# Latent attention: down projection folded into the up weights, pooling mask and maximum in one VectorE step, pieces in a new order

### What does this kernel compute?

```python
# pooling: one score per token, softmax under one of three masks, for each sequence
attn_in = jnp.tanh(jnp.einsum('bsd,da->bsa', hidden, W1) + b1)
scores = jnp.einsum('bsa,a->bs', attn_in, v)
masked_scores = jnp.where(mask, scores[:, None, :], NEG_INF)
p = jax.nn.softmax(masked_scores, axis=-1)
pooled = jnp.einsum('bjl,bld->bjd', p, hidden) / cnt[..., None]
# attention, 16 heads of 64, on x = pooled
latent_kv = x @ w_kv_down          # 128 -> 128
kv = latent_kv @ w_kv_up           # 128 -> 2 * 1024
q = (x @ w_q).reshape(Bx, Tx, N_HEAD, HEAD_SIZE)
att = softmax(causal(q k^T * HEAD_SIZE ** -0.5))
x = x + (att @ v).reshape(Bx, Tx, HD) @ w_out
```

### Which lines change?

The down weights are loaded transposed, and the product with the up weights is formed once, so k and v come from the pooled input directly. VectorE adds the pooling mask to the scores in PSUM and takes the maximum in the same instruction (it holds the negated sum, so the exponential has scale -1). The four lists of pieces are laid out anew, `hold` goes from 18 to 12 and `heat` from 40 to 32, and `hold` waits for the folded weights.

```diff
         def pe_heat(e, b, n):
             if b == 0:
+                turn_over(e, 4, n)
+
+        def pe_hold(e, b, n):
+            if b == 0:
+                e.wait_ge(sem("fold"), 4)
                 turn_over(e, 2, n)
 
         def pe_warm(e, b, n):
                 e.wait_ge(sem("v_sb"), 4 * B)
                 turn_over(e, 5, n)
 
+        def folded(c):
+            return (Wk, Wv)[c // 2][:, (c % 2) * 512:(c % 2 + 1) * 512]
+
+        def pe_fold(e, b):
+            if b == 0:
+                e.wait_ge(sem("aw_in"), 80)
+                for c in range(4):
+                    e.matmul(bank(c), Wd_turned, folded(c), start=True, stop=True).then_inc(sem("fold_ps"), 1)
+
+        def act_fold(e, b):
+            if b == 0:
+                for c in range(4):
+                    e.wait_ge(sem("fold_ps"), c + 1)
+                    e.activation(folded(c), bank(c), ACT.Copy).then_inc(sem("fold"), 1)
+
         def pe_x2t(e, b):
             e.wait_ge(sem("mo_acc"), 4 * b + 4)
-            wait(e, sem("x2T"), 3 * b)
+            wait(e, sem("pmx"), b)
...
         def pe_S(e, b):
-            e.wait_ge(sem("x2T"), 3 * b + 2)
+            e.wait_ge(sem("x2T"), 2 * b + 2)
             wait(e, sem("yTe"), 8 * (b - 2) + X2T_AFTER[2] + 1)
             e.matmul(bank(4)[:, S:2 * S], cv[0:32, :], at_[0:32, :], start=True, stop=True).then_inc(sem("x2T_ps"), 1)
 
-        def act_S(e, b):
+        def dve_pmax(e, b):
             e.wait_ge(sem("x2T_ps"), 3 * b + 3)
-            wait(e, sem("pm"), b - 1)
-            e.activation(Sb[b % 2], bank(4)[:, S:2 * S], ACT.Copy).then_inc(sem("x2T"), 1)
-
-        def gp_mask(e, b):
+            e.wait_ge(sem(f"pk{b % 2}"), 16 * (b // 2) + 16)
             wait(e, sem("pPT_ps"), b)
-            e.wait_ge(sem(f"pk{b % 2}"), 16 * (b // 2) + 16)
-            e.wait_ge(sem("x2T"), 3 * b + 3)
-            e.tensor_tensor(pM, fold(chosen[b % 2][:, 0:PAIR], 2), Sb[b % 2].unsqueeze(1).to_broadcast([P, 2, S]), ALU.add
-                            ).then_inc(sem("pm"), 1)
-
-        def dve_pmax(e, b):
-            e.wait_ge(sem("pm"), b + 1)
-            e.tensor_reduce(pmx, pM, AX_X, ALU.max, negate=True).then_inc(sem("pmx"), 1)
+            for jc in range(2):
+                m = e.tensor_tensor_reduce(pM[:, jc, :], bank(4)[:, S:2 * S], chosen[b % 2][:, jc * S:(jc + 1) * S],
+                                           -1.0, 3.0e38, ALU.add, ALU.min, pmx[:, jc:jc + 1])
+            m.then_inc(sem("pmx"), 1)
 
         def act_pexp(e, b):
             e.wait_ge(sem("pmx"), b + 1)
             for jc in range(2):
-                e.activation(pM[:, jc, :], pM[:, jc, :], ACT.Exp, bias=pmx[:, jc:jc + 1],
+                e.activation(pM[:, jc, :], pM[:, jc, :], ACT.Exp, bias=pmx[:, jc:jc + 1], scale=-1.0,
                              accum_out=psm[:, jc:jc + 1]).then_inc(sem("pexp"), 1)
...
-        def pe_lat(e, b):
-            e.wait_ge(sem("pT"), b + 1)
-            if b == 0:
-                e.wait_ge(sem("aw_in"), 80)
-            e.matmul(bank(5, S), Wd, pTb, start=True, stop=True).then_inc(sem("lat_ps"), 1)
-
-        def act_lat(e, b):
-            e.wait_ge(sem("lat_ps"), b + 1)
-            e.activation(latT, bank(5, S), ACT.Copy).then_inc(sem("lat"), 1)
-
         def pe_q(e, b, c):
             if c == 0:
                 e.wait_ge(sem("pT"), b + 1)
+                if b == 0:
+                    e.wait_ge(sem("aw_in"), 80)
             else:
                 e.wait_ge(sem("q_sb"), 4 * b + c)
             if c == 2:
 
         def pe_k(e, b, c):
             if c == 0:
-                e.wait_ge(sem("lat"), b + 1)
+                e.wait_ge(sem("pT"), b + 1)
+                if b == 0:
+                    e.wait_ge(sem("fold"), 4)
             else:
                 e.wait_ge(sem("ka_sb" if c == 2 else "kv_sb"), 2 * b + (c + 1) // 2)
             for i in range(2):
-                m = e.matmul(fold(bank(5), 2)[:, i, :], Wk[:, (2 * c + i) * P:(2 * c + i + 1) * P], latT,
+                m = e.matmul(fold(bank(5), 2)[:, i, :], Wk[:, (2 * c + i) * P:(2 * c + i + 1) * P], pTb,
                              start=True, stop=True)
             m.then_inc(sem("k_ps"), 1)
 
                 e.wait_ge(sem("ka_sb"), 2 * b + 2)
             else:
                 e.wait_ge(sem("v_sb"), 4 * b + c - 1)
-            e.matmul(bank(6 - c % 2), latT[:, (c % 2) * P:(c % 2 + 1) * P], Wv[:, (c // 2) * 512:(c // 2 + 1) * 512],
+            e.matmul(bank(6 - c % 2), pTb[:, (c % 2) * P:(c % 2 + 1) * P], Wv[:, (c // 2) * 512:(c // 2 + 1) * 512],
                      start=True, stop=True).then_inc(sem("v_ps"), 1)
...
             if p - 1 in X2T_AFTER and b + 2 < B:
-                e.wait_ge(sem("x2T"), 3 * b + 7 + X2T_AFTER.index(p - 1))
+                if p - 1 == X2T_AFTER[2]:
+                    e.wait_ge(sem("pmx"), b + 3)
+                else:
+                    e.wait_ge(sem("x2T"), 2 * b + 5 + X2T_AFTER.index(p - 1))
...
 ATT_GP = """
-gather:l1 gather:0 norm:4 norm:5 norm:6 norm:7 norm:n0 mask norm:n1 norm:n2 norm:n3"""
+norm:l7 norm:0 norm:1 norm:2 gather:0 norm:3 norm:4 norm:5 norm:6 gather:1"""
 ATT_PE = """
-score:3 v:l1 turn:0 V:2 turn:1 values:l7 warm:l2 score:4 turn:2 V:3 o2 turn:3 values:0 hold:18 pturn fx score:5 pool turn:4 values:1
-fc score:6 turn:5 lat turn:6 values:2 q:0 turn:7 score:7 k:0 warm:l8 fqturn q:1 fu:0 turn:8 values:3 fu:1 warm:l23 turn:9 score:n0
-heat:40 x2t turn:10 q:2 turn:11 k:1 values:4 turn:12 warm:5 score:n1 q:3 turn:13 at k:2 values:5 warm:3 turn:14 score:n2 fq2turn k:3
-turn:15 S v:0 values:6 fd"""
+score:4 turn:2 o2 hold:12 pturn score:5 turn:3 values:0 fx turn:4 warm:l2 pool score:6 fc turn:5 values:1 turn:6 q:0
+score:7 turn:7 k:0 values:2 warm:l8 turn:8 turn:9 fqturn q:1 fu:0 score:n0 values:3 fu:1 k:1 turn:10 turn:11 fold
+heat:32 x2t q:2 warm:5 turn:12 score:n1 values:4 q:3 k:2 at warm:l23 turn:13 score:n2 values:5 v:0 fq2turn k:3 S
+turn:14 turn:15 score:n3 values:6 v:1 turn:n0 fd values:7 warm:3 turn:n1 V:n2 V:n3"""
 ATT_ACT = """
-prob:6 pexp turned:1 V:3 prob:7 pturned yturned:0 turned:3 prob:8 fx prob:9 yturned:1 prob:10 turned:5 prob:11 lat
-yturned:2 q:0 prob:12 prob:13 fqturned turned:7 q:1 fg:0 yturned:3 fg:1 turned:9 x2t prob:14 prob:15 q:2 turned:11
-yturned:4 k:1 prob:n0 at prob:n1 prob:n2 yturned:5 turned:13 q:3 k:3 S v:0 turned:15 prob:n3 prob:n4 yturned:6 v:1
-V:n2 yturned:7 prob:n5"""
+pexp yturned:l7 v:l1 prob:4 prob:5 turned:1 prob:6 V:2 V:3 prob:7 prob:8 prob:9 pturned yturned:0 fx turned:3
+prob:10 prob:11 turned:5 q:0 prob:12 yturned:1 prob:13 turned:7 yturned:2 fqturned turned:9 q:1 fg:0 fg:1 yturned:3
+prob:14 x2t q:2 k:1 prob:15 yturned:4 turned:11 q:3 prob:n0 at prob:n1 turned:13 yturned:5 prob:n2 fold k:3
+turned:15 prob:n3 v:0 yturned:6"""
 ATT_DVE = """
-pmax inv:2 turned:2 pnorm tt:8 inv:3 tt:9 x3 tt:10 tt:11 turned:4 inv:4 fc pool tt:12 tt:13 fq tt:14 inv:5 turned:6
-k:0 tt:15 turned:8 inv:6 tt:n0 turned:10 fq2:0 tt:n1 fq2:1 turned:12 inv:7 tt:n2 tt:n3 fq2:2 k:2 inv:n0 fq2turned
-tt:n4 tt:n5 turned:14 fo tt:n6 comb inv:n1 tt:n7 turned:n0"""
+tt:7 pnorm tt:8 inv:2 tt:9 turned:2 x3 comb inv:3 tt:10 tt:11 inv:4 pool turned:4 fc tt:12 tt:13 turned:6 fq inv:5
+tt:14 k:0 tt:15 inv:6 turned:8 tt:n0 tt:n1 turned:10 fq2:0 fq2:1 tt:n2 tt:n3 inv:7 fq2:2 turned:12 k:2 tt:n4 inv:n0
+tt:n5 pmax fq2turned turned:14 fo tt:n6 inv:n1 turned:n0"""
...
+        "kv_down": a["L1_attn_w_kv_down"].T,
```

More of the change, by code:

```diff
@@ L219, in program @@
         chosen = [dts[1][:].rearrange("p a b -> p (a b)")[:, 0:PMASK], zs_[1][:, 0:PMASK]]
-        Sb = [zs_[0][:, k * S:(k + 1) * S] for k in range(2)]
         x2T, at_ = zs_[0][:, 2 * S:3 * S], zs_[0][:, 3 * S:4 * S]
@@ L237, in program @@
         Wo = fold(Wo_, 8)
-        Wd, latT, V_, ssum, sinv, snmx, pM_, pPT_ = carve(a_h1, P, S, 2 * HD, 2 * NH, 2 * NH, 2 * NH, PAIR, PAIR)
+        V_, ssum, sinv, snmx, pM_, pPT_ = carve(a_h1, 2 * HD, 2 * NH, 2 * NH, 2 * NH, PAIR, PAIR)
         V, pM, pPT = fold(V_, 2), fold(pM_, 2), fold(pPT_, 2)
@@ L247, in program @@
         idb = idb_.bitcast(BF16)
-        f1raw, f2raw, f1q_, f2q_, fcw, fcb = carve(xs[:, :], FF, FF, FF // 2, FF // 2, P, P)
+        f1raw, f2raw, f1q_, f2q_, fcw, fcb, Wd_turned = carve(xs[:, :], FF, FF, FF // 2, FF // 2, P, P, P)
         f1q, f2q = f1q_.bitcast(BF16), fold(f2q_.bitcast(BF16), FC)
@@ L337, in tail_sync @@
                 elif t == 4 * TRIPLE:
+                    dma(Wd_turned, io["kv_down"], "aw_in")
                     dma(Wk, io["L1_attn_w_kv_up"][:, 0:HD], "aw_in")
@@ L344, in tail_sync @@
             e.wait_ge(sem("mo_dn"), TILES)
-            dma(Wd, io["L1_attn_w_kv_down"], "aw_in")
             e.sem_inc(sem("out"), 16)
@@ L593, in pe_at @@
         def pe_at(e, b):
-            e.wait_ge(sem("x2T"), 3 * b + 1)
+            e.wait_ge(sem("x2T"), 2 * b + 1)
             if b == 0:
@@ L939, in program @@
         PIECES = dict(
-            gp=dict(gather=(4, gp_gather), mask=(2, gp_mask), norm=(0, gp_norm)),
```

(9 more changed lines are left out.)

### Where does the old version spend its time?

One profiled execution on the slowest core, in us unless ns is written; L12 is line 12 of the kernel. 1 busy time (PEld: TensorE's weight loads), 2 busy tenths in 40 slices (PEclk: granted clock), 3 DMA queues, 4 the chain that ended last, 5 costly groups with the idle time before them and its releaser, 6 DMA issues.

```text
span 1399.5 us, 20416 instructions
## 1 busy us (share of the span) xinstructions
PE 1291.2 (92%) x5640; PEld 734.4 (52%) x5649; DVE 1164.3 (83%) x1686; ACT 1009.5 (72%) x2389; POOL 1115.5 (80%) x684
## 2 busy tenths in 40 slices
PE   6598998999989989989999999899999999999997
PEld 2243443343334344334343355699985666666665
DVE  7899999999999999999999989765545567666664
ACT  4778878878878878878877886433327778887773
POOL 7789999999999999999999997044445777776662
PEclk9799999999999999999999999999999999999999
DMA  4644255254164254344335362513220000000000
GB/s 144 271 187 181 117 224 206 81 242 182 62 260 182 87 222 182 121 201 182 151 159 220 149 191 65 151 47 99 63 68 19 10 16 24 13 20 16 9 9 9
DMA packets 48980, 169.29 MB, mean 121 GB/s; under 512 B 15704, under 2 KB 33436, under 8 KB 40716
## 3 DMA queue, kind: packets, MB, share of 16 engines
q1 hardware_dynamic: 46636, 163.78, 30.8%
q0 software_dynamic: 2272, 4.66, 1.5%
HBM read 160.75 MB, written 7.67 MB: 120 GB/s over the span
## 4 chain that ended last, share of the span: by engine, by line
PE 46%; DVE 24%; ACT 14%; issue 12%; DMA 2%; POOL 1%; DVEq 0%; ACTq 0%; POOLq 0%; SPq 0%
DVE h L1246 13%; ACT banks L1211 10%; PE banks L1281 7%; DVE h L1227 5%; PE banks L403 5%; PE banks L741 3%; PE banks L802 3%; PE banks L779 3%; PE banks L412 3%; PE banks L683 2%; PE banks L698 2%; PE banks L718 2%; PE banks L817 2%; PE banks L1298 2%; PE banks L1132 2%
## 5 line engine op out<-in xcount | busy, mean ns | idle before, releaser
L1252 POOL TENSOR_TENSOR h<-h,Cb 128x1024 f32<-128x1024 f32 (+1 forms) x180 | 584.0, 3267 | 26.2 <-DVE h L1246 15.7
L1246 DVE TENSOR_TENSOR_SCAN h<-banks,h 128x1024 f32<-128x1024 f32 x256 | 573.9, 2277 | 16.3 <-ACT banks L1211 15.9
L1211 ACT ACTIVATE banks<-dt,A_cur 128x255 f32<-128x255 f32 x1024 | 422.2, 461 | 87.0 <-DVE h L1246 84.6
L1281 PE MATMUL banks<-h,ident 128*128 128x512 f32 x1024 | 468.9, 598 | 4.4 <-POOL h L1252 2.7
L1281 PEld LDWEIGHTS banks<-h,ident 128*128 128x128 f32 x1024 | 190.5, 190 | 245.9 <-issue 224.3
L1227 DVE TENSOR_TENSOR h<-Bb,banks 128x1024 f32<-128x1024 f32 (+1 forms) x131 | 204.6, 1567 | 3.7 <-ACT banks L1195 3.7
L1233 POOL TENSOR_TENSOR h<-Bb,u 128x1024 f32<-128x1024 f32 x80 | 188.2, 2362 | 0.1
L771 POOL TENSOR_SCALAR h<-h 128x128 f32<-128x128 f32 (+1 forms) x128 | 96.3, 768 | 56.4 <-DVE h L764 56.2
L771 POOL TENSOR_SCALAR Cb<-Cb,h 128x128 f32<-128x128 f32 (+1 forms) x128 | 102.0, 815 | 33.1 <-DVE h L764 33.1
L1106 PE MATMUL banks<-xn,wF 128*128 128x512 f32 x256 | 115.3, 603 | 7.3 <-ACT xn L1098 7.3
L1106 PEld LDWEIGHTS banks<-xn,wF 128*128 128x128 f32 x256 | 49.0, 193 | 72.1 <-issue 61.5
(11 more groups left out here) (297 smaller groups left out, 2077.1 us busy)
## 6 DMA issues: line engine op xcount, KB each, us to landing
Bb<-scrX SPq DMA_DIRECT2D x32, 2048.0 KB, 8.2
Cb<-scrX SPq DMA_DIRECT2D x32, 2048.0 KB, 9.7
h<-in_L_ffn_w SPq DMA_DIRECT2D x2, 2048.0 KB, 8.8
by_expert<-Cb SPq DMA_DIRECT2D x39, 64.0 KB, 1.5
h<-in_conv_w SPq DMA_DIRECT2D x4, 512.0 KB, 3.9
scr<-h SPq DMA_DIRECT2D x3, 640.0 KB, 14.9
wF<-scr SPq DMA_DIRECT2D x3, 512.0 KB
dt<-in_pmask SPq DMA_DIRECT2D x4, 257.0 KB, 2.8
```

What stands on the lines that cost most here:

```text
L1211: m = e.activation(ps_dA[c % 2][:, g, half, 1:S], dts[q][:, half, i * S + 1:(i + 1) * S], ACT.Exp, scale=A_cur[q][:, s:s + 1])
L1246: e.tensor_tensor_scan(chunk(i, c), ps_dA_flat[c % 2], chunk(i, c), 0.0, ALU.mult, ALU.add).then_inc(sem("scan"), 1)
L1252: e.tensor_tensor(h[i][:, rows(cs), :, :], h[i][:, rows(cs), :, :], both(Cb[i], cs), ALU.mult).then_inc(sem("hC"), len(cs))
L1281: m = e.matmul(bank(5), ident[:], h_flat[i][:, s * HALVES * S:(s + 1) * HALVES * S], start=(s == 0), stop=(s == NS - 1))
```

### How long did it take before?

| what | value |
|---|---|
| time, median of 3 runs | 1399.36 us (1399.24 to 1401.32) |
| profiled execution: its time, and its span | 1401.28 us, 1399.5 us |
| busy over the span: PE, DVE, ACT, POOL | 92%, 83%, 72%, 80% |
| chain that ended last: PE, DVE, ACT, issue | 46%, 24%, 14%, 12% |
| output product (o2) of the first sequence starts | 1107.16 us |
| output products of the sequences after it start | 1148.19, 1189.07, 1229.94, 1270.81, 1311.68, 1350.98, 1378.46 us |
| from the last output product to the end | 21.04 us |

### What was expected?

The prediction took TensorE to set the time from about 1050 to 1350 us. It summed 3.5 us (latent products) and 4 us (order) to 7.5 us, giving 1392 us, with a range of 1385 to 1399.

### What happened to the run time?

Change in run time: -0.68%.

The kernel after takes 1390.61 us (median of 4 runs, 1390.04 to 1392.58) where the kernel before takes 1400.34 us in the runs beside it. The ratio is 0.9932, with a 95% interval of 0.9915 to 0.995: 9.7 us less.

What follows compares the result with a forecast made beforehand.

Steps and rivals of the forecast that it cites:

- TensorE sets the pace: Attention periods: TensorE busy 40.62 of 40.87 us, so only its work counts; other engines have 8 to 13 us of slack.
- The latent product, 0.44 us for each of 8 sequences: TensorE, each sequence: the latent product goes, 0.44 us each, times 8 giving 3.5 us.
- Fewer switches of tile size, 0.6 us a period: TensorE's order: 14 runs of smaller tiles instead of 17, some 0.6 us less per period, about 4 us over 6.5 periods.
- The danger named: New order asks for a transpose or copy too soon: stall over 1.5 us in 7 periods, 1403 us or more; slower 0.09.
- No gain at the start: Start of pooling chain: GpSimd mask (1.26 us) and a ScalarE copy vanish, yet no gain is given.
- the fold's copies ahead of the exponential's table load: Start of pooling chain: four fold copies now precede the 1.28 us table load, which ran beside the mask before.
- The fold's four products and 32 turns: Ahead of the loop: the fold replaces idle turning, so its four 512-column products cost nothing there.
- The last sequence: Last sequence, bound by the softmax chain: keeps its length within 1 us.

### Why was the prediction right, and where a step of it missed?

**Main cause.** The attention part is bound by TensorE, and the change shortens TensorE's period for one sequence from 40.87 to 39.86 us; over six periods this is 6.3 of the 9.7 us. Undoing one part at a time splits the 1.01 us: with the latent product put back in the new order the period was 40.33 us, so the fold is worth 0.47 and the new order with the new mask step 0.54. Another 3.1 us came at the start, between the last expert products and the first output product.

**TensorE sets the pace, the other engines' relief brings nothing.** The prediction said that only work taken off TensorE counts. This held for the load: with an add of GpSimd and two copies of ScalarE put back for each sequence, written to tiles that nobody reads, the period stayed 39.86 us and the time was 1391.3 us. No run has the new order with the old mask steps, so what the shorter mask chain does apart from the order is open.

**The latent product, 0.44 us for each of 8 sequences.** The size was right for this change: 0.47 us in each of five periods, 0.46 in the sixth, and 0.54 in the first chain, where it stood bare (1051.73 to 1052.27). But the step took the product's length for its price, and that isn't so in the old order. With the fold alone in the old order the kernel took 1401.06 us, no faster than before, at a period of 40.81 us. The product had stood between two transposes, at a place where TensorE would else wait for ScalarE's copy of the first one; without it 0.30 us of idle time appeared and the two transposes ran 1.18 us to the values product in place of 1.24. With one pair of q products moved into that place the period was 40.39 us. So the fold's gain depends on an order that has something else to put there. The new order has no such pair of transposes ahead of the values product that waits. This step failed as an argument and came out right as a number, which is luck.

**Fewer switches of tile size, 0.6 us a period.** The prediction counted runs of small tiles (products on 64 or 32 rows or columns), 17 before and 14 after, and priced a run at 0.2 us. Measured were 0.54 us for the whole order with its mask step. Three transposes moved in the kernel after, so that two more runs arise, made the period 40.01 us. One of the two runs cost 0.15 us at a place without waits (3.24 against 3.09 us). The other cost 0.18 us but took the place of a wait of 0.18 us, so the period shows 0.15 us for both. Three runs at 0.15 are 0.45 us. Another 0.09 us comes from a wait behind one score of the next sequence: from that score to the next piece it takes 1.13 us before and 1.04 after, where 0.86 is usual. That these two make up all of the 0.54 is an account from the traces; no run separated them.

**The danger named was real.** The way to end slower was a copy asked for sooner than ScalarE delivers it, 1.5 us a period. The change doesn't fall into it, but a neighbour does: four transposes moved behind a score, the same work, gave 1.32 us of waits per period and 1403.96 us, 13 us above the kernel after. ScalarE was idle for about a fifth of each period in both.

**No gain at the start: a miss, by about 2 us.** The prediction gave the first pooling chain no gain. From the last expert products to the first output product it took 77.04 us after and 80.14 before. Of these 3.10 us the forecast held 0.9, as the latent products of two sequences. The 3.10 us fall in three parts.

- Up to the transpose of the pooling probabilities, 1.19 us (20.59 against 21.78).
- The first latent product, 0.54 us.
- From the first q product to the first output product, 1.37 us (53.52 against 54.89). Three other traces in the old order have 54.87 to 54.98 here, and three others in the new order with the fold 53.83 to 54.15, so this part is the first round of the new order. The latent product that stood in it brought nothing here in the old order (54.87 and 54.89 with it, 54.97 and 54.98 without); in the new order the part was not split further.

The exponential has no share in the 1.19 us as far as its own wait goes: it comes 2.5 us behind the score product, and came 2.6 us behind it before. That next to nothing would be gained there was seen rightly, but not why. The prediction named the fold's copies ahead of the exponential's table load, and these cost 0.1 us at most. With no fold copies, in the kernel with the latent product put back, it took 2.5 us as well, as VectorE had a sum to finish ahead of the mask.

What changed is TensorE's clock, and with it the idle `hold` products. Before, TensorE had been idle 1.96 us ahead of the chain's first transpose, and its granted clock was then 0.63 and 0.52 in two stretches of 4 us, the lower of its two levels of 1.2 and 2.4 GHz for most of that time. The fold's four products and 32 turns stand in front after, and cost nothing there, as forecast. The gap is 0.45 us and the clock 0.97 from 1039 to 1043 us, so the chain takes 2.77 us from its first transpose to the end of the score product and not 3.73. In the next 4 us the clock falls to 0.61 after too. The `hold` products run there, and the transpose of the probabilities stands behind them in TensorE's list: it starts 1.18 us (before) and 0.95 us (after) later than the probabilities are ready.

The kernel before with eight more turns kept a clock of 1.00 and had this transpose 0.69 us and its first output product 0.65 us sooner. The other 0.5 us of the 1.19 no run split; the fewer `hold` turns (12 and not 18) and the one-step mask are candidates.

The clock gate itself is described in the Trainium skill, TensorE: Matmul & The Clock Gate, in the section What's actually happening: full speed has to be earned by activity, and an idle TensorE falls to half. The traces agree on the two levels, 0.50 and 1.00, though a gap of 2.25 us in the kernel before with eight more turns was followed by a clock of 1.00.

**The last sequence** kept its length: 27.48 and 27.30 us, as forecast. The sixth period, the last with some work of a further sequence, gained 1.29 us, more than a full period's 1.01; 0.46 of it is the latent product.

In sum 7.5 us were forecast and 9.7 measured. From the first output product on the kernel gained 6.6 us, and the forecast had as much there, 2.6 for six latent products and 4 for the order if all of that is put there. What was missing is the start.

### What carries over to other kernels?

The length of an instruction on the busiest engine is not its price: look at what the next instruction behind it waits for, and ask if that would be ready without it. Removing work pays where other work can stand in its place, so removal and reordering have to be tried together; here the fold alone gave 0.06 us a period and 0.47 with the order. And where an engine works through its list in order, one piece moved behind the next on another engine can come back as more than 1 us of waits, even if the engine that serves it is idle a fifth of the time: here one transpose moved behind a score brought 1.32 us, and the kernel without that one move had none of it. Idle products meant to keep the clock up can hold back the next real piece: here it started about 1 us after its input was ready, in both kernels. No run left them out.

### What did the runs show of the hardware?

- A change between full 128x128 tiles and 64-row or 64-column tiles costs TensorE some time that no idle time shows: 0.15 us at one place and 0.18 at another for one run more (in and out again), and nothing where a transpose moved without making a new run, in 32-bit products at full clock.
- A busy share near 99% hid this. The Trainium skill says in Perfetto Trace Analysis, in the section on identifying the most-contended engine, that the busy share of matmuls is not a good measure of how near the limit TensorE is. The traces agree: the period with 39.61 us busy of 39.86 and the one with 40.62 of 40.87 do the same attention, apart from a product of 0.44 us.
- Idle stretches of 1.87 us (kernel with the latent product put back) and 1.96 us (kernel before) ahead of sparse work were each followed by a granted clock near 0.5 for some 7 to 10 us, and products of 256 columns then took about twice as long (four records 2.07 us, and 1.13 at full clock). An idle stretch of 2.25 us in the kernel before with eight more turns, also ahead of sparse work, was followed by a clock of 1.00.
